# A fused deformable-convolution and graph-attention kernel: another order for the pair stage's lead-in, its gathers and its matmuls

## The chip, the cores and the metric

The kernel runs on one core of a Trainium2 chip. The metric is device time in microseconds (us), the median of the runs. The engines are PE (matrix multiply, with its weight loads shown apart as PEld), DVE (vector), ACT (scalar, activation functions), POOL (GpSimd, which here issues the gathers) and SP (which issues the plain DMAs). Each runs its own list of instructions in order, and they meet at semaphores.

## The reference

The input is four images of 128 channels and 32 x 32 pixels: 4096 tokens of 128 values. A deformable convolution is added to it, then a block on tokens: a graph attention with 4 heads scores 4 experts for each token, and the two best experts' outputs are added.

```
x = x + dcnv2(_ln_c(x))                          # sampled 3x3 convolution
t = tokens(x);  n = _ln_t(t)
h = (n @ W_gat).reshape(M, HEADS, NUM_EXPERTS)
a_src = (h * att_src).sum(-1);  a_dst = (h * att_dst).sum(-1)
e  = leaky_relu(a_src[src] + a_dst[dst], 0.2)    # 524288 drawn edges and self loops
ee = exp(e - e_max[dst])                         # softmax over the edges of a dst
agg = segment_sum(h[src] * alpha[:, :, None], dst) + b_gat
scores = layernorm(agg, ln_gamma, ln_beta).reshape(M, HEADS, NUM_EXPERTS).mean(1)
topk_s, topk_i = top_k(scores, 2);  w = softmax(topk_s)
out = sum_e gate_e * (gelu(n @ W1[e] + b1[e]) @ W2[e] + b2[e])
t = t + out
```

The indices are drawn over 32768 nodes. Those at or past 4096 are clipped when gathered, and edges whose dst is past the end drop out of the sums; few edges are left with both ends inside.

## The kernel before

**Sampling, 0 to about 495 us.** For each of NT = 32 tiles of 128 tokens, POOL issues nine gathers (line 496), ACT and DVE scale the corners (907, 1156), PE turns them (629) and multiplies (640). Beside this DVE filters the edges: it keeps the largest keys of each segment of 256 by rounds of MAX8 and MATCH_REPLACE8 (`keep`), then of all segments (`pick_pairs`, lines 1268 and 1269, eight keys a round). PE and ACT compute expert outputs in units: 32 units (4 experts x 8 blocks of 512 tokens), each of them `up` (688, two matmuls), `hidden` on ACT (921, Gelu), `down` (701, 16 passes) and `outputs` on DVE (1201).

**The pair stage, about 546 to 663 us.** What is left of the edges, up to PC = 80 columns of 128 pairs, is worked on in NSUB = 8 steps of SUB = 10 columns. For a step:

- POOL gathers the source rows, one DMA of 128 rows for a column (line 516), into one of GOT = 3 buffers. The buffer is free again when `pair_used` is raised by `weighted`. From column LEAD = 25 on, each gather also waits until PE has summed the column 25 back (`spread_used`).
- SP broadcasts the low digits of dst (`digits_in`, 410), DVE turns them into one-hots (`turned_digits`, 1373), and PE picks the dst logits with them (`dst_logits`, 780, 20 passes into banks 2, 3 and 7).
- DVE: `dst_sums` (1360, 1362) reads those banks; a last instruction (1363) raises `dst_read`, which the next `dst_logits` but one waits for. `hots` (1314) makes the group one-hots, `logits` the exponents' arguments (it needs the step's gathers), ACT the exponential (968), `weighted` (1327) the messages, and `spreads` (1334, 1335) two operands for each column.
- PE: `add_pairs` (791) adds each column into banks 0 and 1, four passes for a column.

DVE's order in step p: columns 0-1, `hots` and `dst_sums` of step p + 1, `turned_digits(p + 2)`, columns 2-4, `logits(p + 1)`, columns 5-6, `weighted(p + 1)`, `outputs` of the unit before, columns 7-9. PE's: the step's unit `up`, columns 0-4, `dst_logits(p + 2)`, columns 5-6, `down`, columns 7-9. PAIR_UNIT = 24 says which unit stands in step 0, so that units 24 to 31 fill the eight steps.

**The lead-in between them, about 495 to 546 us.** OWN = 56 of the pairs' columns come from each partition's own keys. The keys of rounds OWN to PICKED are sent to 32 partitions (`rest`, SP line 407), sorted there by twelve more rounds of `pick_pairs` and sent back (`pairs2`, 426), which gives the other 24 columns, needed from step 5 on. Meanwhile the last image's tokens are normed, turned and projected; `token_rows(3)` (1220 to 1224) writes rows that SP stores to DRAM (`rows(3)`, 394 and 395) and that every gather of the pair stage needs (`rows_out`). All orders here are written out by hand in the code, engine by engine.

## Time and profile before

| | us |
|---|---|
| median of 3 runs | 705.23 (704.62 to 706.15) |
| the profiled execution's own time | 705.23 |
| its span, first to last instruction | 703.5 |
| PE busy | 544.7 (77%) |
| DVE busy | 537.5 (76%) |
| POOL busy | 412.8 (59%) |
| ACT busy | 380.6 (54%) |
| granted PE clock, mean share of full speed | 0.868 |

Busy time is a sum over stages with different limits, so it doesn't tell what a change in one place is worth. The chain of waits does: it is followed back from the last instruction to what released each step. A line's number is the line of the kernel before; "issue" and "remote" at a wait mean that the profile shows nothing that the engine waited for.

### The profile page before, as it was taken

How to read it: one execution, taken by the hardware profiler on the slowest of the kernel's cores; microseconds unless marked ns; L12 is line 12 of the kernel's file. 1: busy time of each engine (PE TensorE's matmuls, PEld its weight loads, DVE VectorE, ACT ScalarE, POOL GpSimd, SP SyncE). 2: the span in 40 equal slices, each digit the busy share in tenths (PEclk: the TensorE clock that was granted, in tenths of full speed). 3: DMA queues.
4: the chain of work that ended last, by engine and by line, in shares of the span. 5: the costliest groups of instructions: out<-in, count | busy, mean ns of one | idle time of the engine just before them, and what ended most of it. 6: DMA issues, size and time to landing. Idle time of an engine off the chain costs nothing.

```text
span 703.5 us, 11085 instructions
## 1 busy us (share of the span) xinstructions
PE 544.7 (77%) x3723; PEld 467.6 (66%) x3723; DVE 537.5 (76%) x1617; ACT 380.6 (54%) x1023; POOL 412.8 (59%) x435
## 2 busy tenths in 40 slices
PE   6466878786679789797798898979955489998625
PEld 4364867676668679686686687758744378888624
DVE  6775799987996677875776787768954599967897
ACT  4364849766558566675575675756501222233137
POOL 2275657667677667676776766765037466663032
PEclk8668989998888799899998989989967599999959
DMA  8666757565565575565666556555031082100003
GB/s 257 198 195 179 230 162 224 169 188 170 169 193 167 166 199 170 178 191 153 183 151 211 171 145 180 169 146 142 1 69 29 8 12 61 28 9 5 2 1 119
DMA packets 58197, 94.97 MB, mean 135 GB/s; under 512 B 21916, under 2 KB 36892, under 8 KB 58140
## 3 DMA queue, kind: packets, MB, share of 16 engines
q0 software_dynamic: 25600, 76.50, 37.8%
q1 hardware_dynamic: 32540, 17.75, 11.1%
q8 instruction: 30, 0.49, 0.3%
q14 instruction: 27, 0.22, 0.1%
HBM read 87.49 MB, written 6.71 MB: 134 GB/s over the span
## 4 chain that ended last, share of the span: by engine, by line
PE 57%; DVE 17%; issue 10%; ACT 6%; POOL 4%; another core or an unknown queue 3%; DMA 2%; SPq 0%; DVEq 0%; POOLq 0%
PE bank L629 16%; PE bank L640 8%; PE bank L688 8%; PE bank L791 7%; PE bank L701 7%; POOL arena L496 4%; PE bank L660 4%; PE bank L591 3%; PE bank L780 2%; ACT arena L907 2%; ACT arena L1000 2%; DVE arena L1156 1%; DVE padded L1258 1%; DMA arena<-cells,idx_i 1%
## 5 line engine op out<-in xcount | busy, mean ns | idle before, releaser
L496 POOL DMA_INDIRECT arena<-cells,idx_i x288 | 317.2, 1102 | 162.3 <-issue 73.5
L907 ACT ACTIVATE arena<-arena,corner_w 128x128 f32<-128x128 f32 x672 | 206.9, 393 | 36.7 <-DMA arena<-cells,idx_i 30.0
L629 PE MATMUL bank<-ident,arena 128*128 128x128 f32 x1152 | 166.6, 296 | 62.0 <-issue 29.3
L629 PEld LDWEIGHTS bank<-ident,arena 128*128 128x128 f32 x1152 | 145.4, 154 | 95.3 <-issue 84.0
L516 POOL DMA_INDIRECT padded<-src_rows,pk_src x80 | 79.1, 988 | 51.8 <-PE bank L791 20.9
L1156 DVE TENSOR_TENSOR arena<-arena,corner_w 128x640 f32<-128x640 f32 x96 | 79.0, 823 | 33.8 <-DMA arena<-cells,idx_i 28.5
L915 ACT COPY scratch<-bank 128x384 f32<-128x384 f32 x96 | 45.6, 475 | 107.0 <-remote 64.9
L640 PE MATMUL bank<-dcnw_sb,scratch 128*128 128x128 f32 x576 | 93.4, 298 | 10.6 <-issue 10.5
L921 ACT ACTIVATE scratch<-bank,b_sb 128x512 f32<-128x512 f32 x64 | 44.0, 690 | 92.6 <-PE bank L688 47.4
L640 PEld LDWEIGHTS bank<-dcnw_sb,scratch 128*128 128x128 f32 x576 | 82.4, 212 | 14.5 <-issue 14.2
L688 PE MATMUL bank<-chan,w_sb 128*128 128x512 f32 x128 | 75.3, 683 | 7.5 <-issue 7.4
L791 PE MATMUL bank<-scratch,arena 128*128 128x120 f32 (+8 forms) x320 | 62.9, 347 | 12.8 <-issue 8.1
L701 PE MATMUL bank<-w_sb,scratch 128*128 128x128 f32 x512 | 66.4, 283 | 5.0 <-issue 5.0
L791 PEld LDWEIGHTS bank<-scratch,arena 128*128 128x128 f32 x320 | 53.9, 198 | 22.8 <-issue 14.2
L701 PEld LDWEIGHTS bank<-w_sb,scratch 128*128 128x128 f32 x512 | 63.9, 200 | 6.1 <-issue 5.8
L1258 DVE TENSOR_TENSOR padded<-lanes,kept_lohi 128x3584 bf16<-128x3584 bf16 x32 | 65.0, 2030 | 1.1
L1242 DVE MAX8 kept<-keys 128x8 f32<-128x256 f32 x128 | 54.5, 426 | 3.2
L660 PE MATMUL bank<-padded 128*128 128x128 bf16 x448 | 37.6, 238 | 13.1 <-issue 13.1
L1244 DVE MATCH_REPLACE8 keys<-kept,keys 128x256 f32<-128x256 f32 x112 | 45.8, 409 | 0.0
L660 PEld LDWEIGHTS bank<-padded 128*128 128x128 bf16 x448 | 32.5, 108 | 19.1 <-issue 17.8
L688 PEld LDWEIGHTS bank<-chan,w_sb 128*128 128x128 f32 x128 | 23.2, 211 | 16.2 <-issue 15.8
L591 PE MATMUL bank<-padded,offw_sb 128*96 128x272 f32 x96 | 29.7, 453 | 1.6 <-issue 0.9
(259 smaller groups left out, 629.9 us busy)
## 6 DMA issues: line engine op xcount, KB each, us to landing
arena<-cells,idx_i POOLq DMA_INDIRECT x288
scratch<-in_L_ffn_edge_index_dram SPq DMA_DIRECT2D x32, 128.0 KB
padded<-lo_rows SPq DMA_DIRECT2D x8, 320.0 KB
chan<-in_x_dram SPq DMA_DIRECT2D x4, 512.0 KB, 5.3
cells<-n_tok SPq DMA_DIRECT2D x4, 512.0 KB, 4.0
out_dram<-chan SPq DMA_DIRECT2D x8, 256.0 KB, 2.0
cells<-n_tok SPq DMA_DIRECT2D x4, 448.0 KB, 4.8
padded<-src_rows,pk_src POOLq DMA_INDIRECT x80
```

The source lines that it names most:

```text
L496: nc.gpsimd.indirect_dma_start(cell[:, u, k, :, :].rearrange("p c f -> p (c f)"), None, squares[t // TB], bass.IndirectOffsetOnAxis(ap=idx ...
L516: nc.gpsimd.indirect_dma_start(src_got[:, u, c, :], None, src_rows[:, :], bass.IndirectOffsetOnAxis(ap=pk_src[:, j:j + 1], axis=0)).then_i ...
L629: mm = nc.tensor.matmul(banks[m % 2][:, j * P:(j + 1) * P], cell[:, t % 2, 3 * g + j, c, :], ident[:, :], is_transpose=True, start=(c == 0 ...
L640: mm = nc.tensor.matmul(banks[2 + t % 2][:, 0:C], samp[:, t % 2, k, :], dcnw_sb[:, k, :], start=(k == 0), stop=(k == K - 1))
L660: mm = nc.tensor.matmul(hist, both[0], both[1], start=(c == 0), stop=(c == CAP // 2 - 1))
L688: nc.tensor.matmul(banks[4 + f][:, :], w1_sb[:, e, f * P:(f + 1) * P], chan[:, s * 512:(s + 1) * 512], start=True, stop=True).then_inc(up_ ...
L701: mm = nc.tensor.matmul(banks[6][:, q * C:(q + 1) * C], hid[:, (n % 2) * NF + f, q * P:(q + 1) * P], w2_sb[:, e, f, :], start=(f == 0), st ...
L791: mm = nc.tensor.matmul(sum_part[q][:, lo * VAL:hi * VAL], code_hot[:, r, q * P:(q + 1) * P], spread[:, r, 0:hi - lo, :], start=False, sto ...
L907: ins = nc.scalar.activation(cell[:, u, k, c, :], cell[:, u, k, c, :], ACT.Copy, scale=corner_w[:, t, k, c:c + 1])
L1156: V.tensor_tensor(spots, spots, weights.unsqueeze(2).to_broadcast([P, CORNERS - BY_ACT, C]), ALU.mult)\
L1242: done(V.max(top, ka))
L1258: ins = V.tensor_tensor(onehots[:, h, :, :].rearrange("p c (j f) -> p c j f", f=4), lanes[:, :, :].unsqueeze(1).to_broadcast([P, CAP, LO / ...
```

## The change

It makes five edits, all from the last sixth of the sampling stage on.

1. POOL: the wait on `spread_used` from column LEAD on goes; only `pair_used`, once in ten gathers, holds them.
2. SP: `rows(3)` is issued right after `rows(2)`, ahead of the digits and of `rest`; the `rest` DMAs come after `digits_in(1)`. `rest` and `rest_top` lie in `arena`, not in `scratch`.
3. `dst_read` and its DVE instruction go. `dst_logits(p)` waits for `pair_lg` >= p, which `logits(p - 1)` raises, later on DVE than `dst_sums(p - 1)`. In the loop PE takes `dst_logits(p + 1)` at the head of step p, and DVE takes `turned_digits` after `weighted`.
4. PAIR_UNIT is 25: one unit more stands ahead of the loop, step 7 has none.
5. DVE's lead-in: two of the six rounds OWN to PICKED stay ahead of `token_rows(3)` and four go behind `turned_digits(0)`; rounds of the rest are split 5 and 7 (before 3, 3 and 6); `hots(1)` moves into step 0. On PE `down(19)` stands ahead of the last convolution matmul, and `down(20)` ahead of the last turns.

```diff
-        rest = scratch[0:32, NSC - 4 * (PICKED - OWN) - REST - 8:NSC - REST - 8]
-        rest_top = scratch[0:32, NSC - REST - 8:NSC]
+        rest = arena[0:32, at:at + 4 * (PICKED - OWN)]
+        at += 4 * (PICKED - OWN)
+        rest_top = arena[0:32, at:at + REST + 8]
-        PAIR_UNIT = 24
+        PAIR_UNIT = 25
-        LEAD = 25
...
-            rows(2)
-            sp.wait_ge(picked, 1)
-            for q in range(4):
-                n = PICKED - OWN
-                sp.dma_start(rest[:, q * n:(q + 1) * n], pairs2[32 * q:32 * q + 32, OWN:PICKED]).then_inc(rest_in, 16)
+            for b in range(2, B):
+                rows(b)
...
             digits_in(0)
-            rows(3)
             digits_in(1)
+            sp.wait_ge(picked, 1)
+            for q in range(4):
+                n = PICKED - OWN
+                sp.dma_start(rest[:, q * n:(q + 1) * n], pairs2[32 * q:32 * q + 32, OWN:PICKED]).then_inc(rest_in, 16)
...
                     j = p * SUB + c
-                    if j >= LEAD:
-                        pool.wait_ge(spread_used, NR + j - LEAD + 1)
...
                 if p == 0:
                     pe.wait_ge(last_read, 1)
                 else:
-                    pe.wait_ge(dst_read, p)
+                    pe.wait_ge(pair_lg, p)
...
-            down(n0 + 1)
-            dst_logits(0)
+            down(n0 + 2)
             up(n0 + 3, 0)
             up(n0 + 3, 1)
-            down(n0 + 2)
-            dst_logits(1)
+            dst_logits(0)
             down(n0 + 3)
+            up(n0 + 4, 0)
+            up(n0 + 4, 1)
+            down(n0 + 4)
             for p in range(NSUB):
                 n = PAIR_UNIT + p
-                up(n, 0)
-                up(n, 1)
+                if p < NSUB - 1:
+                    dst_logits(p + 1)
+                if n < UNITS:
+                    up(n, 0)
+                    up(n, 1)
                 for e in range(NE):
-                    if e == 2 and p < NSUB - 2:
-                        dst_logits(p + 2)
-                    if e == 3:
+                    if e == 3 and n < UNITS:
                         down(n)
...
-            pick_pairs(pairs2, pairs1[:, :], OWN, PICKED - OWN, True)
-            outputs(n0)
+            outputs(n0)
+            pick_pairs(pairs2, pairs1[:, :], OWN, 16, False)
             token_rows(B - 1, 3)
...
+            outputs(n0 + 1)
             turned_digits(0)
-            ve.wait_ge(rest_in, 64)
-            pick_pairs(rest_top, rest, 0, 24, False)
+            pick_pairs(pairs2, pairs1[:, :], OWN + 16, PICKED - OWN - 16, True)
...
+            ve.wait_ge(rest_in, 64)
+            pick_pairs(rest_top, rest, 0, 40, False)
+            outputs(n0 + 3)
+            ve.wait_ge(amax_done, 1)
             dst_sums(0, 0)
-            outputs(n0 + 2)
-            hots(1, 1)
-            pick_pairs(rest_top, rest, 48, 48, True)
+            pick_pairs(rest_top, rest, 40, 56, True)
```

On POOL, where the pair stage's gathers stand, before (each row is a gather of one column; the first waits for the stored rows and the indices):

```order
L516 DMA padded<-src_rows,pk_src 128x24 [waits pair_idx_ready,rows_out]
L516 DMA padded<-src_rows,pk_src 128x24 x24
L516 DMA padded<-src_rows,pk_src 128x24 [waits spread_used] x5
L516 DMA padded<-src_rows,pk_src 128x24 [waits spread_used,pair_used]
L516 DMA padded<-src_rows,pk_src 128x24 [waits spread_used] x9
```

and now:

```order
L513 DMA padded<-src_rows,pk_src 128x24 [waits pair_idx_ready,rows_out]
L513 DMA padded<-src_rows,pk_src 128x24 x29
L513 DMA padded<-src_rows,pk_src 128x24 [waits pair_used]
L513 DMA padded<-src_rows,pk_src 128x24 x9
L513 DMA padded<-src_rows,pk_src 128x24 [waits pair_used]
```

The first wait of a gather for pair work moves from the 26th to the 31st, and later ones stand at every tenth.

On PE, from the stored rows' last use to the first pair columns, before (L701 is `down`, L688 `up`, L780 `dst_logits`, L791 `add_pairs`):

```order
L765 MATMUL bank<-trow,last_row 128x24 [waits rows_ready]
L701 MATMUL bank<-w_sb,scratch 128x128 [waits y_ready,hid_ready]
...
L780 MATMUL bank<-a_dst_heads,chan 128x64 [waits last_read,lo_ready]
...
L688 MATMUL bank<-chan,w_sb 128x512 [waits hid_ready,t_copied] x2
L701 MATMUL bank<-w_sb,scratch 128x128 [waits y_ready,hid_ready]
...
L780 MATMUL bank<-a_dst_heads,chan 128x96 [waits dst_read,lo_ready]
...
L688 MATMUL bank<-chan,w_sb 128x512 [waits hid_ready,t_copied] x2
L791 MATMUL bank<-scratch,arena 128x120 [waits spread_ready]
```

and now:

```order
L762 MATMUL bank<-trow,last_row 128x24 [waits rows_ready]
L698 MATMUL bank<-w_sb,scratch 128x128 [waits y_ready,hid_ready]
...
L685 MATMUL bank<-chan,w_sb 128x512 [waits hid_ready,t_copied] x2
L777 MATMUL bank<-a_dst_heads,chan 128x64 [waits last_read,lo_ready]
...
L698 MATMUL bank<-w_sb,scratch 128x128 [waits y_ready,hid_ready]
...
L777 MATMUL bank<-a_dst_heads,chan 128x96 [waits pair_lg,lo_ready]
...
L685 MATMUL bank<-chan,w_sb 128x512 [waits hid_ready,t_copied] x2
L788 MATMUL bank<-scratch,arena 128x120 [waits spread_ready]
```

`dst_logits` of step 1 now waits for `logits(0)` of DVE and stands right ahead of the loop's first `up`.

## Rows read from the trace of the kernel before

**Rows 1.** By stretch: length; busy PE, PEld, DVE, ACT, POOL; PEclk; DMA; GB/s

```profile
532.00:546.00 14.00, 5.74 (x26) 3.47 (x24) 7.19 (x31) 1.49 (x2) 10.65 (x12) 0.75 0.20 35
546.00:558.00 12.00, 3.74 (x9) 2.00 (x8) 4.21 (x13) 1.93 (x4) 5.46 (x7) 0.50 0.06 5
...
603.00:623.00 20.00, 20.00 (x114) 17.34 (x113) 17.02 (x56) 7.52 (x9) 13.93 (x15) 1.00 0.15 22
623.00:643.00 20.00, 17.04 (x108) 15.74 (x108) 13.52 (x45) 4.18 (x5) 12.00 (x13) 1.00 0.10 9
```

**Rows 2.** The chain of waits, 500 to 704 us: start, length, what

```profile
576.96 2.22 PE bank L780 x20
...
580.81 1.78 PE bank L701 x16
...
585.03 1.72 PE bank L688 x4
...
661.55 1.35 PE bank L791 x12
```

**Rows 3.** Timeline of DVE, lead-in: start, length, instruction, [idle before <-releaser]

```profile
501.04 0.42 DVE L1268 MAX8 pairs<-pairs 128x8 f32<-128x256 f32 x1
...
502.02 0.43 DVE L1268 MAX8 pairs<-pairs 128x8 f32<-128x256 f32 x1
...
508.90 0.15 DVE L1224 COPY act_gate<-ident 128x1 f32<-128x1 f32 x1
...
516.71 0.89 DVE L1373 TENSOR_SCALAR chan<-padded,part_f 128x1280 f32<-128x1280 bf16 x1 [7.03 <-DMA padded<-lo_rows]
...
524.90 0.42 DVE L1360 TENSOR_TENSOR arena<-bank,scratch 128x256 f32<-128x256 f32 x1
...
527.37 0.15 DVE L1363 COPY act_gate<-ident 128x1 f32<-128x1 f32 x1
...
532.22 0.40 DVE L1314 TENSOR_TENSOR scratch<-iota_f,pk_hi 128x240 f32<-128x240 f32 x1
...
532.84 0.35 DVE L1268 MAX8 scratch<-scratch 32x8 f32<-32x192 f32 x1
...
533.67 0.35 DVE L1268 MAX8 scratch<-scratch 32x8 f32<-32x192 f32 x1
```

**Rows 4.** Timeline of DVE, 538 to 558 us

```profile
538.78 0.20 DVE L1319 TENSOR_TENSOR padded<-padded 128x40 f32<-128x40 f32 x1
...
541.68 0.29 DVE L1321 SCALAR_TENSOR_TENSOR padded<-padded 128x80 f32<-128x80 f32 x1 [2.59 <-issue]
543.10 0.20 DVE L1323 TENSOR_TENSOR padded<-padded 128x40 f32<-128x40 f32 x1 [1.12 <-DVE padded L1321]
544.77 0.37 DVE L1327 TENSOR_TENSOR scratch<-padded 128x200 f32<-128x200 f32 x1 [1.47 <-issue]
...
553.67 0.55 DVE L1362 TENSOR_REDUCE padded<-arena 128x16 f32<-128x384 f32 x1 [5.98 <-remote]
555.89 0.56 DVE L1360 TENSOR_TENSOR arena<-bank,scratch 128x384 f32<-128x384 f32 x1 [1.67 <-remote]
```

**Rows 5.** Timeline of SP's queue, lead-in

```profile
507.90 2.51 SPq L407 DMA_DIRECT2D scratch<-pairs  x4
510.46 1.47 SPq L416 DMA_DIRECT2D lo_rows<-lo_digits  x1
...
513.48 0.43 SPq L394 DMA_DIRECT2D src_rows<-trow  x1
```

**Rows 6.** Timeline of POOL, the pair stage's gathers

```profile
520.05 1.19 POOL L516 DMA_INDIRECT padded<-src_rows,pk_src  x1 [10.02 <-DMA dst_rows<-a_dst]
...
550.46 0.95 POOL L516 DMA_INDIRECT padded<-src_rows,pk_src  x1 [0.30 <-issue]
556.42 0.95 POOL L516 DMA_INDIRECT padded<-src_rows,pk_src  x1 [5.02 <-PE bank L791]
```

**Rows 7.** Groups of instructions by line and shape, DVE, 545 to 663 us

```profile
L1334 DVE TENSOR_SCALAR arena<-iota_f,pk_code 128x256 f32<-128x256 f32 x80 | 29.9, 374 | 0.0
```

More of the change, by code:

```diff
@@ L756, in _ @@
             mm.then_inc(spread_used, NR)
+            down(n0 + 1)
             up(n0 + 2, 0)
@@ L1492, in _ @@
             V.tensor_copy(hist_sb[LO:P, :], hist_acc[LO:P, LO:2 * LO]).then_inc(hist_copied, 1)
+            outputs(n0 - 1)
+            residual(NT - 1)
+            token_scale(B - 1)
+            hots(0, 0)
             token_inverse(B - 1)
@@ L1541, in _ @@
                     weighted(p + 1, 1 - u)
-                outputs(PAIR_UNIT + p - 1)
+                if p < NSUB - 2:
+                    turned_digits(p + 2)
+                spreads(p, u, 3)
                 if p == 0:
```

47 lines of the change are left out of this document (17 added, 30 removed).

## The prediction, on record before the changed kernel ran

> **What bounds the kernel now.** I read the chain of waits first, then busy time by stretch, then the timelines of DVE, SP and POOL where the change works. The sampling stage ends at about 495 us and the change leaves its order alone up to the last six groups, so I cost only what comes behind. There are three parts there. From 585.03 to 662.9 us the chain is PE alone, `up`, `add_pairs`, `dst_logits`, `down`, with hardly a gap [rows 2]: PE is busy 20.00 of 20 us from 603 to 623 [rows 1]. The engine that sets the end of the pair stage is PE, and a microsecond of matmul taken out of the loop's last six steps is a microsecond won. From about 546 to 585 us DVE leads and PE waits for its columns. Ahead of it, in the lead-in from 500 to 546 us, the chain lies on DVE and on the digits that it needs: DVE stands idle for 7.03 us until the first broadcast lands, at 516.7 [rows 3], then sorts, and reaches `logits(0)` at 538.78 [rows 4].
>
> One thing in the trace matters more than any order. From 539 to 558 us all three compute engines crawl, though nothing that the profile names holds them. DVE waits 2.59, 1.12, 1.47, 5.98 and 1.67 us between instructions that follow one another [rows 4], 12.8 us out of 19.0 (538.9 to 557.9); PE is busy for 3.74 us of the 12 from 546 to 558 [rows 1]. Over the same time POOL issues gathers at a steady pace, 25 of them one behind the other from 520.05 to 551.4 us, and then stops, because column 26 waits for PE (5.02 us, [rows 6]). The crawl begins some 15 us after POOL starts and ends some 5 us after it stops. The granted clock is 0.50 there [rows 1], that is 1.2 GHz, but that can't stretch a wait between two DVE instructions. I take the stream of gathers as the likeliest cause. That is a correlation in one trace: what the two share is not visible.
>
> **The change part by part.** The sum is made against the profiled execution, 705.23 us, of which 703.5 is its span. It equals the median of the runs.
>
> *The last groups of sampling and the projection.* On DVE the key turning and eight of the 56 picks' rounds move by one group each; corners there wait for gathers anyhow, so this costs nothing while the ACT scaling beside it is the later one. `token_rows(3)` depends on a chain in which the last convolution matmul now stands behind `down(19)`, 1.78 us [rows 2], and `residual` behind the histogram copies; in return `down(20)` no longer stands between the turns and the projection, 1.8 us. I take the two as equal: the rows are ready at 508.9 to 509.1, as now [rows 3]. Bounds are -1 and +2 us.
>
> *SP.* Now four `rest` issues (2.51 us) come first, then the digits' store at 510.46, and `rows(3)` waits behind it until 513.48 [rows 5]. With the new order `rows(3)` takes its two issues, an estimate of 1.0 us from the 0.43 us of the first [rows 5], from 509.1, and the store is issued at 510.1, 0.3 us earlier. From its issue to the digits' landing it is 6.25 us (510.46 to 516.71), so they land at 516.4. The gathers can begin once the rows have landed. They start at 520.05 now, 6.6 us after 513.48, with two broadcasts in flight beside them; from 509.1, and with less beside, that is 512.5 to 515.7. So POOL starts 4.4 to 7.5 us sooner. By itself that saves nothing, since DVE comes to `logits(0)` at 538.78, behind ten gathers and their landing (520.05 + 12.5 us).
>
> *DVE up to `logits(0)`.* A round on 256 keys is 0.98 us (501.04 to 502.02) and one on the 192 of the rest 0.83 us (532.84 to 533.67) [rows 3]. From 516.4: `turned_digits(0)` 0.9, four large rounds and the last MAX8 4.35, the marks for lost pairs 0.5, so the keys are picked at 522.1, which was 507.8. `outputs` and `turned_digits(1)` are hidden: `rest` takes SP 2.5 us to issue and I give it 2 us to land, 526.7. Five small rounds 4.15, `outputs` 0.6, `dst_sums(0)` 2.6 (524.90 to 527.5, [rows 3]), seven rounds and a MAX8 6.2, marks 0.6: `logits(0)` at 540.8. That is **+2.0 us** on the path. PE's part hides behind it: `dst_logits(0)` waits for `last_read`, at 522.4, and even with `down(23)` it is done before 530.
>
> *`hots(1)`* moves behind that point, onto DVE's path in step 0: 0.6 us (532.22 to 532.84, [rows 3]). **+0.6 us.** What it left was a place where DVE had stood idle anyway.
>
> *`dst_logits` and `dst_read`.* `pair_lg` >= p is raised a step ahead of the need for p >= 2, so the wait is free; for p = 1 it holds PE until 541.6, when PE has nothing else to do than unit 25. What is queued behind it is `up(25)` and the columns. DVE asks for step 1's dst logits only after two columns and `hots(1)`, some 2 us later, and they take 2.2 us in three parts, the first after 0.9: nothing is lost. In the loop the same reading now starts only when PE has finished the step before, so DVE can't run more than two columns ahead at that point. While PE is the bound this costs DVE waits that nobody pays for. The dropped copy saves 0.15 us a step on DVE, nothing on PE.
>
> *PE's loop.* One unit less, 1.72 + 1.78 = 3.5 us [rows 2]; one `dst_logits` more, that of step 1, 2.22 us [rows 2]. While PE is the bound that is **-1.3 us**. Cover for the unit taken forward is the lead-in, where PE waits 8 us and more for DVE. If DVE rather than PE were the bound in the middle of the loop, this term would be nought; if the extra `dst_logits` falls into the part where DVE leads, it would be -3.5.
>
> *The gathers' stream.* This is the term that decides. POOL may now issue 30 gathers, not 25, before any of them waits, and `pair_used` for the next ten is raised by `weighted(0)`, which DVE reaches about when the 30th is out. Five more are 6.25 us of stream, at 1.25 us each (520.05 to 550.46 is 24 of them, [rows 6]). At the share of time that DVE lost in the crawl, 12.8 of 19.0, they cost **+4.2 us**. The ends lie far apart. Downward the whole 12.8 us may go, since the stream starts sooner and DVE and PE still wait for digits and keys in its first part; upward the next ten gathers follow with no gap, another 12.5 us at the same share, +8.5.
>
> The sum is 2.0 + 0.6 - 1.3 + 4.2 = +5.5 us, so 710.7 us.
>
> **Rivals.** *Faster: the crawl shrinks.* Its first 15 us, in which nothing slowed, may be counted in work rather than time; or the stream now lies beside the wait for the digits (to 516.4) and PE's wait for `last_read` (to 522.4), and its end comes sooner. For it speaks that POOL starts 4 to 7 us earlier, against it that its end does so only if it stops after 25. With half of the 12.8 us gone, 2.0 + 0.6 - 1.3 - 6.4 = -5.1, or 700.1 us. It decides if more than 1.5 us of the crawl goes.
>
> *No link.* The crawl has another cause and comes in the same size: +1.3 us, 706.5 us, hardly to be told from no change. The edits then do what they say, and the lead-in and loop trade.
>
> *The stream never breaks.* POOL goes through forty or fifty gathers, since slow engines still raise `pair_used` in time: 5.5 + 8.5 = +14.0, 719.2 us. In the loop bursts of ten come where shorter ones stood; PE is short of 3.0 us from 623 to 643 even now [rows 1], which may be a small case of the same.
>
> *Contention of DVE and POOL.* The 80 TENSOR_SCALAR of the columns take 374 ns in the mean [rows 7]; if the gathers collided with all of them and each took 0.18 us more, DVE would do 14.4 us more, of which I count half on the path, as PE bounds the other half: 1.3 + 7.2 = +8.5, 713.7 us. The Trainium skill's page "SBUF — State Buffer", section "Who interferes with whom", states that DVE in its two-port modes and GpSimd share a port pair, held for a whole instruction by whoever comes first. No row here shows a TENSOR_SCALAR of the columns held up for long, and the number of gathers stays 80, which speaks against more collisions.
>
> **How the numbers follow.** Forecast 710.7 us: 0.43. Shrinking crawl, 700.1: 0.20. No link, 706.5: 0.15. Unbroken stream, 719.2: 0.15. Contention, 713.7: 0.07. A difference of 0.2%, 1.4 us, is about what a measurement can tell from no change. Faster by more has the second case and little else, 0.21; within it most of the third, 0.14; slower the rest, 0.65. The range reaches from 699 to 721: it takes in the second case's centre and the fourth's, and leaves out the ends at which the crawl goes wholly (693.7) or grows beyond ten gathers. The likeliest side alone would be 706.7 to 721.
>
> **What would show it.** First gather of the pair stage at 512.5 to 515.7 us, and 30 or more at 1.25 us. `logits(0)` at about 541 if no crawl reaches that far, later by what it costs. DVE's waits with "issue" or "remote" between 530 and 570, added up: over 13 us for the forecast, about 13 for no link, under 7 for the faster rival, over 20 for the unbroken stream. In the loop PE should stay the chain from about step 2, with `up` pairs in seven of the eight steps, and DVE should wait for `dst_logits` at each step. The prediction is wrong if the crawl isn't where POOL streams, or if the digits, not the sorting, end the lead-in later than 516.4 us.

## The result: 39 us slower in the profiled execution, with a stop of 24.7 us in its chain

| | before | after |
|---|---|---|
| median, us | 704.92 (703.91 to 706.15) | 744.51 (741.27 to 811.16) |
| ratio, 95% interval | | 1.0515 (1.0469 to 1.0562) |
| the profiled execution's own time, us | 705.23 | 744.2 |
| its span, us | 703.5 | 742.4 |
| granted PE clock, mean | 0.868 | 0.862 |
| first gather of the pair stage | 520.05 | 508.39 |
| last column added, us | 662.9 | 701.4 |

(The median of after includes one execution of 811 us, in a disturbed state; the ratio is of undisturbed ones alone and comes to some 36 us.) The forecast was 710.7 us with a range of 699 to 721. The sign was right; the size was missed by 34 us. The first gather's place is no effect of the change by itself: the five traces in which the order of before ran, with the edits of this study, have it at 504.0 to 520.1 us, thirteen with the new order at 502.0 to 515.9. What lies behind the pair stage has kept its length: 703.5 - 662.9 = 40.6 us before, 742.4 - 701.4 = 41.0 after. The whole loss is in the pair stage and its lead-in. Line numbers are those of the kernel that ran: in after L513 is the gather, L788 `add_pairs`, L698 `down`, L1200 `outputs`, L920 `hidden`, L1326 `weighted` and L1378 what raises `pair_used`.

The windows of after, ten microseconds each, as those of [rows 1] (busy us of each engine, number of instructions, granted PE clock, DMA share, GB/s):

```profile
520.00:530.00 10.00, 7.07 (x28) 5.55 (x27) 3.78 (x15) 0.00 (x0) 7.54 (x8) 0.72 0.20 45
530.00:540.00 10.00, 0.00 (x0) 0.00 (x0) 0.00 (x0) 0.00 (x0) 7.56 (x8) 0.62 0.10 10
540.00:550.00 10.00, 0.00 (x0) 0.00 (x0) 0.00 (x0) 0.00 (x0) 4.72 (x5) 0.50 0.07 7
550.00:560.00 10.00, 3.78 (x16) 3.48 (x16) 8.29 (x29) 2.55 (x3) 0.00 (x0) 0.67 0.00 1
...
580.00:590.00 10.00, 2.54 (x6) 2.02 (x7) 2.54 (x11) 0.00 (x0) 6.08 (x7) 0.50 0.74 16
610.00:620.00 10.00, 3.51 (x13) 2.52 (x12) 5.46 (x15) 2.55 (x3) 3.36 (x4) 0.71 0.06 6
```

For twenty microseconds PE, DVE and ACT execute nothing at all, and POOL issues gathers as if nothing were the matter, until its thirty are out at 546.20 us. What the kernel before showed as a crawl (PE busy for 3.74 of 12 us, [rows 1]) is here a full stop. DVE's timeline on either side of it, and the first and last gathers of POOL beside it:

```profile
525.85 0.33 DVE L1268 MATCH_REPLACE8 arena<-arena 32x192 f32<-32x192 f32 x1
551.02 0.69 DVE L1200 TENSOR_TENSOR arena<-bank,b_sb 128x512 f32<-128x512 f32 x1 [24.84 <-remote]
```

```profile
508.39 1.19 POOL L513 DMA_INDIRECT padded<-src_rows,pk_src  x1 [3.50 <-DMA dst_rows<-a_dst]
...
545.26 0.94 POOL L513 DMA_INDIRECT padded<-src_rows,pk_src  x1 [0.30 <-issue]
562.44 1.00 POOL L513 DMA_INDIRECT padded<-src_rows,pk_src  x1 [16.23 <-DVE act_gate L1378]
601.97 0.94 POOL L513 DMA_INDIRECT padded<-src_rows,pk_src  x1 [14.07 <-DVE act_gate L1378]
622.98 1.34 POOL L513 DMA_INDIRECT padded<-src_rows,pk_src  x1 [8.71 <-DVE act_gate L1378]
```

DVE stops 17.8 us after the first gather (526.18 - 508.39) and goes on 4.8 us after the end of the thirtieth (551.02 - 546.20). What PE and ACT do on either side shows what they stand at:

```profile
521.31 3.73 PE L698 MATMUL bank<-w_sb,scratch 128*128 128x128 f32 x16
524.83 2.24 PE L685 MATMUL bank<-chan,w_sb 128*128 128x512 f32 x4
552.31 3.78 PE L698 MATMUL bank<-w_sb,scratch 128*128 128x128 f32 x16 [25.24 <-ACT scratch L920]
```

```profile
550.99 1.27 ACT L920 ACTIVATE scratch<-bank,b_sb 128x512 f32<-128x512 f32 x2 [35.26 <-remote]
```

DVE stands before `outputs`, which waits for a `down` of PE, and that had ended at 525.04. ACT, idle since 515.73, stands before the `hidden` of an `up` (L685) that PE had ended at 527.07, and PE waits for ACT. So DVE and ACT each stand at a wait for another engine's signal whose cause lay behind them, and start 24 us late. Whether the signal or the start is late, the trace doesn't tell. It isn't signals between engines alone: in the crawl of before DVE waits 1.12 us for its own result [rows 4]. Nothing speaks for instructions that were late to load: the trace's instruction queues moved no packet between 521 and 551 us, and the next one came at 552.0, when DVE and ACT ran again.

The chain of waits has the stop as one piece, and its smaller kin in the loop:

```profile
526.18 24.74 another core or an unknown queue
...
607.43 3.10 another core or an unknown queue
611.90 3.62 another core or an unknown queue
634.43 3.08 another core or an unknown queue x2
653.88 3.20 another core or an unknown queue
658.18 1.03 another core or an unknown queue
```

In after POOL's gathers come in 30, then 20, then three times ten without a break, where those of before came in 25 and then in tens and fewer. Each unbroken row has its stall: beside the 20 (562 to 588 us) PE gets one matmul through each 1.4 us, with no releaser named. (The store of two-byte packets that is treated below is issued at 577.45, in the same stretch; PE's gaps begin ahead of it, at 575.62.) PE's timeline there:

```profile
581.70 0.42 PE L788 MATMUL bank<-scratch,arena 128*128 128x160 f32 x1 [1.70 <-issue]
583.10 0.42 PE L788 MATMUL bank<-scratch,arena 128*128 128x160 f32 x1 [0.98 <-issue]
584.52 0.43 PE L788 MATMUL bank<-scratch,arena 128*128 128x160 f32 x1 [1.01 <-issue]
585.94 0.43 PE L788 MATMUL bank<-scratch,arena 128*128 128x160 f32 x1 [0.99 <-issue]
```

One number serves for all comparisons below, the **common standstill**: the time in which none of PE, DVE and ACT executes anything, in gaps over 0.35 us, from the first gather of the pair stage to the last matmul. I added it up from the timelines of the three engines. It is 12.2 us before and 36.9 after, 24.7 us more; the rest of the 39 us isn't in common standstill, and stretches as the one just shown, in which the engines crawl, are what I take for most of it.

Standstill isn't the same as time lost, though, because the kernel before crawls too. DVE's `weighted` of steps 1 and 5, before and then after, tells where the loss arises:

```profile
562.00 0.35 DVE L1327 TENSOR_TENSOR scratch<-padded 128x200 f32<-128x200 f32 x1
619.96 0.37 DVE L1327 TENSOR_TENSOR scratch<-padded 128x200 f32<-128x200 f32 x1 [2.47 <-issue]
```

```profile
571.19 0.35 DVE L1326 TENSOR_TENSOR scratch<-padded 128x200 f32<-128x200 f32 x1
664.22 0.36 DVE L1326 TENSOR_TENSOR scratch<-padded 128x200 f32<-128x200 f32 x1
```

With the great stop behind it, after is only 9.2 us later than before. By step 5 it is 44.3 us later, and at the last column 38.5. So the greater part of the loss comes behind the stop, beside the row of 20 and the rows of ten.

### The profile page after: what moved, and what is told of

Same layout as the page of the kernel before. It is cut to its first block, busy times and chain, and to the rows that moved or that the text cites. A ratio compares the mean times of both kernels' runs of the same rounds, so it can differ in the third digit from the quotient of the medians.

```text
span 742.4 us, 11079 instructions
## 1 busy us (share of the span) xinstructions
PE 551.0 (74%) x3723; PEld 472.0 (64%) x3723; DVE 535.5 (72%) x1609; ACT 378.4 (51%) x1022; POOL 407.1 (55%) x435
## 4 chain that ended last, share of the span: by engine, by line
PE 43%; DVE 19%; issue 13%; POOL 8%; another core or an unknown queue 8%; ACT 5%; DMA 2%; SPq 0%; DVEq 0%
PE bank L626 11%; POOL arena L495 8%; PE bank L788 7%; PE bank L637 5%; PE bank L698 5%; PE bank L685 4%; PE bank L588 3%; PE bank L657 2%; PE bank L777 2%; ACT arena L906 2%; DVE arena L1155 1%; DVE padded L1257 1%; ACT arena L999 1%; PE bank L567 1%
## 5 line engine op out<-in xcount | busy, mean ns | idle before, releaser
L495 POOL DMA_INDIRECT arena<-cells,idx_i x288 | 313.0, 1087 | 158.4 <-issue 74.3
L626 PE MATMUL bank<-ident,arena 128*128 128x128 f32 x1152 | 161.9, 292 | 54.6 <-issue 33.5
L626 PEld LDWEIGHTS bank<-ident,arena 128*128 128x128 f32 x1152 | 141.6, 151 | 88.5 <-issue 76.3
L513 POOL DMA_INDIRECT padded<-src_rows,pk_src x80 | 78.0, 975 | 74.5 <-DVE act_gate L1378 48.1
L920 ACT ACTIVATE scratch<-bank,b_sb 128x512 f32<-128x512 f32 x64 | 43.6, 689 | 139.2 <-remote 81.8
L698 PE MATMUL bank<-w_sb,scratch 128*128 128x128 f32 x512 | 70.9, 296 | 28.3 <-ACT scratch L920 25.4
L788 PE MATMUL bank<-scratch,arena 128*128 128x120 f32 (+8 forms) x320 | 69.3, 367 | 27.5 <-DVE scratch L1334 16.1
L698 PEld LDWEIGHTS bank<-w_sb,scratch 128*128 128x128 f32 x512 | 67.6, 211 | 30.6 <-ACT scratch L920 26.4
L788 PEld LDWEIGHTS bank<-scratch,arena 128*128 128x128 f32 x320 | 57.4, 206 | 39.0 <-DVE scratch L1334 18.3
L685 PE MATMUL bank<-chan,w_sb 128*128 128x512 f32 x128 | 70.0, 640 | 1.3 <-issue 1.3
L1359 DVE TENSOR_TENSOR arena<-bank,scratch 128x384 f32<-128x384 f32 (+12 forms) x24 | 11.0, 460 | 36.8 <-PE bank L777 21.4
L1200 DVE TENSOR_TENSOR arena<-bank,b_sb 128x512 f32<-128x512 f32 x24 | 16.4, 685 | 29.3 <-remote 24.8
```

The lines of the kernel that those rows point to most:

```text
L495: nc.gpsimd.indirect_dma_start(cell[:, u, k, :, :].rearrange("p c f -> p (c f)"), None, squares[t // TB], bass.IndirectOffsetOnAxis(ap=idx ...
L513: nc.gpsimd.indirect_dma_start(src_got[:, u, c, :], None, src_rows[:, :], bass.IndirectOffsetOnAxis(ap=pk_src[:, j:j + 1], axis=0)).then_i ...
L626: mm = nc.tensor.matmul(banks[m % 2][:, j * P:(j + 1) * P], cell[:, t % 2, 3 * g + j, c, :], ident[:, :], is_transpose=True, start=(c == 0 ...
L685: nc.tensor.matmul(banks[4 + f][:, :], w1_sb[:, e, f * P:(f + 1) * P], chan[:, s * 512:(s + 1) * 512], start=True, stop=True).then_inc(up_ ...
L698: mm = nc.tensor.matmul(banks[6][:, q * C:(q + 1) * C], hid[:, (n % 2) * NF + f, q * P:(q + 1) * P], w2_sb[:, e, f, :], start=(f == 0), st ...
L788: mm = nc.tensor.matmul(sum_part[q][:, lo * VAL:hi * VAL], code_hot[:, r, q * P:(q + 1) * P], spread[:, r, 0:hi - lo, :], start=False, sto ...
```

## Experiments

Eighteen kernels ran, in five groups on several chips. The kernel before took 694 to 703 us there, on three chips (705 in the runs above), so only ratios to it within a group are compared; between groups a per cent is not sure. The ratios that the argument compares most, sorted by what was done to the gathers (the others stand with their runs):

| gathers in the pair stage | order of before | order of after |
|---|---|---|
| wait for used columns, lead 25 | 1 (before) | 1.021 (e1) |
| no such wait | 1.027 (e2) | 1.052 (after) |
| pause after each ten | 1.012 (e5, with lead 25) | 1.013 (e4), 0.999 (e6, with lead 25) |
| 1.77 us each for the first 30 | 1.010 (e10, with lead 25) | 1.034 (e11), 1.007 (e9, with lead 25) |

### One part undone, one part alone

> The changed kernel with one thing undone: a gather j >= 25 again waits until column j - 25 has been used. Theory (the unbroken stream of gathers freezes the other engines): POOL now stops after 25 gathers, at 508.4 + 31 = 539 us, the freeze that lasted from 526.2 to 551.1 us is shorter, and the later bursts of ten break up, so their stalls (3.10, 3.62, 3.08, 3.20 us and more) mostly go. Most of the 39 us comes back: 705 to 722 us. Rival (the new order of SP, DVE and PE is what costs it, or the earlier start of the stream by itself): the first 25 gathers come as fast as in the changed kernel, so the freeze stays whole and the time stays at 735 to 746 us.

```diff
                 for c in range(SUB):
                     j = p * SUB + c
+                    if j >= 25:
+                        pool.wait_ge(spread_used, NR + j - 25 + 1)
```

709.7 us against 694.2, ratio 1.0211 (1.0133 to 1.0290). The stop starts 17.6 us after the first gather (507.29) and is as complete as in after while it lasts, but it is 6.8 us shorter, as POOL stops after 25 (the common standstill is 18.2 us):

```profile
524.84 17.95 another core or an unknown queue
```

> The kernel before with only the gathers' wait for used columns taken away. Theory (unbroken stream): 30 gathers instead of 25 from 520 us, then bursts of ten: the waits of 12.8 us between 539 and 558 grow to 20 us and more, and stalls come beside each later burst: 720 to 745 us. Rival (the new order is what costs it): 703 to 708 us, as before.

```diff
-                    if j >= LEAD:
-                        pool.wait_ge(spread_used, NR + j - LEAD + 1)
```

717.8 us, ratio 1.0270 (1.0160 to 1.0380). Forty gathers now come without a break (506.87 to 556.95), as `weighted(0)`, at 530.6, frees the first buffer before thirty are out. DVE's waits without a releaser begin at 525.4, 18.6 us after the first gather, and the chain has, on ACT,

```profile
531.90 31.61 another core or an unknown queue
```

So taking the wait away costs 2.7% in the old order and 3.0% in the new one (1.0515 / 1.0211). This is the larger half of the loss. The other half, 2.1%, is the rest of the change while a stream of 25 still runs unbroken.

> The changed kernel with the gathers held to 18 ahead of the columns used. Theory (unbroken stream, counted in gathers since its start): POOL stops after 18 gathers, at 508.4 + 22.5 = 531 us, some 5 us after the place where the freeze began in the changed kernel (14 to 15 gathers in), so at most a few us of stall are left, and the time falls below the kernel before: 692 to 702 us. Rival (new order): 735 to 746 us. Between: if the later steps wait for gathers that are now issued too late, DVE waits for them at each step and the time is 705 to 715 us.

The same edit as in the first, with 18 for 25. Ratio 1.0485 (1.0412 to 1.0558), far from what the theory said. The stop did shrink, to 8.22 us from 527.21, 17.6 us after the first gather at 509.62. But now DVE waits for gathers. Its waits, longest sum first (total, times, longest):

```profile
DVE padded L1320 <- DMA padded<-src_rows,pk_src: 30.1, 7, 10.0
DVE arena L1361 <- PE bank L779: 10.2, 5, 4.5
DVE arena L1202 <- remote: 8.3, 1, 8.3
```

The longest, 10.0 us, stands behind the store of small packets treated below; the others are gathers issued too late. A lead cut short is no cure: the 9.7 us that it saves in the stop against e1 come back threefold in waits for data, of which e1 has none to speak of.

### Is it gathers, their rate, or a busy POOL?

> The changed kernel where POOL waits after each ten gathers until these ten have landed, and goes on at once. The number of gathers issued ahead stays as in the changed kernel, the stream only gets short pauses. Theory A (something fills up while the gathers come back to back, and needs a pause to empty): two pauses of 2 to 5 us in the first thirty shrink the freeze by half or more, 710 to 730 us. Theory B (the mere amount of gathers on the way beside the other engines' work counts): the freeze of 25 us stays, 735 to 750 us.

```diff
+                if p > 0:
+                    pool.wait_ge(pair_in[(p - 1) % GOT], 16 * SUB * ((p - 1) // GOT + 1))
                 for c in range(SUB):
```

703.1 us, ratio 1.0130 (1.0048 to 1.0212). By the ratios three quarters of the loss go with pauses of mostly 1.7 to 2.6 us, although POOL still may issue thirty gathers and more ahead. The windows where after showed zeros:

```profile
530.00:540.00 10.00, 7.00 (x32) 5.88 (x32) 6.05 (x22) 1.52 (x2) 6.82 (x7) 0.69 0.23 44
540.00:550.00 10.00, 7.12 (x35) 6.84 (x36) 8.96 (x41) 4.18 (x5) 5.96 (x7) 0.66 0.08 8
```

The common standstill is 7.1 us. So it isn't the number of gathers issued ahead; it is their coming without a pause.

> The changed kernel with a memset of 128 x 512 numbers on POOL, waited for, ahead of each of the 80 gathers of the pair stage: POOL works without a break, but a gather comes each 1.9 to 2.5 us instead of each 1.25. Theory (the rate of gathers counts): the stretch without PE, DVE and ACT is gone or under 5 us. Rival (a POOL that is busy for long is what stops the others): the stall grows, as POOL is now busy for 60 us in a row. The time isn't the question; if gathers come every 2.3 us, 80 take 184 us, and POOL ends later than the columns can wait for: 710 to 750 us.

```diff
                     j = p * SUB + c
+                    nc.gpsimd.memset(pace[:, :], 0.0).then_inc(paced, 1)
+                    pool.wait_ge(paced, j + 1)
                     nc.gpsimd.indirect_dma_start(
```

Ratio 1.0200 (1.0119 to 1.0281), common standstill 14.4 us, against the 5 or less expected, but none of it in the first 36 us. POOL is busier than ever, and the others work:

```profile
530.00:540.00 10.00, 5.16 (x25) 3.38 (x23) 9.21 (x33) 2.66 (x3) 8.37 (x13) 0.84 0.07 8
540.00:550.00 10.00, 8.48 (x44) 7.29 (x44) 8.77 (x27) 4.18 (x5) 8.64 (x12) 0.73 0.17 42
```

A busy POOL stops nobody; gathers at 1.25 us do, gathers at 1.77 don't. Of what is left, the gap of 7.8 us at 570 lies in a wait of DVE for gathers to land (21.1 us in all, the longest 9.0); I come back to it.

> The changed kernel with a memset of 128 x 2 numbers ahead of each gather of the pair stage: an estimate of 1.4 to 1.5 us for a gather instead of 1.25 (no pause) or 1.77 (the large memset). If something fills at the rate of the gathers and empties at a steady rate, the onset, 18 us at 1.25 us a gather and none in 56 us at 1.77, moves out: a freeze that begins 25 us or more after the first gather and is shorter, ratio 1.01 to 1.035. If a threshold between 1.25 and 1.4 is all there is, there is no freeze, 0.99 to 1.01. If only long pauses help, the freeze stays at 18 us, 1.045 or more.

The same with a tile of 128 x 2: a gather each 1.34 us. Ratio 1.0234 (1.0188 to 1.0279), standstill 7.8 us in 14 gaps, none over 1.3. The engines don't stop, they crawl, from 21 us after the first gather (524.05, first gather 503.16) on. PE beside POOL's gathers, which start at 555.0, 556.34, 557.68, 559.02 and 560.36:

```profile
555.41 0.89 PE L793 MATMUL bank<-scratch,arena 128*128 128x160 f32 x2 [0.80 <-issue]
556.81 0.96 PE L793 MATMUL bank<-scratch,arena 128*128 128x160 f32 x3 [0.51 <-issue]
558.30 0.87 PE L793 MATMUL bank<-scratch,arena 128*128 128x160 f32 x2 [0.53 <-issue]
559.71 0.69 PE L793 MATMUL bank<-scratch,arena 128*128 128x160 f32 x2 [0.54 <-issue]
```

Two or three matmuls get through for each gather. None of the three expectations was met as written: onset hardly later, but no full stop. It would fit something that the gathers fill and that empties at a steady pace: with 1.25 us a gather it stays full and lets nobody in; with 1.34 a little room comes free behind each; with 1.77 it never fills; ten gathers and a pause of some 2 us, 1.5 us a gather in the mean, nearly never. That is a picture, not a finding; no run looked at such a thing.

> The changed kernel where each of the first 30 gathers of the pair stage fetches 64 rows instead of 128 (the other half of src_got is set to zero, so half of the pairs of these columns carry no message). Same number of gathers, half the DMA packets. Theory A (packets, or the work per row, fill something): the freeze of 24 us is gone or starts twice as late, and the time falls by 15 to 30 us against the changed kernel, 1.01 to 1.03 of before. Theory B (the number of gather instructions counts): the freeze still begins some 14 gathers in and ends about 5 us after the last; it is shorter only as far as a gather of 64 rows is shorter for POOL.

```diff
+                    n = 64 if p < GOT else P
                     nc.gpsimd.indirect_dma_start(
-                        src_got[:, u, c, :], None, src_rows[:, :],
-                        bass.IndirectOffsetOnAxis(ap=pk_src[:, j:j + 1], axis=0)).then_inc(pair_in[u], 16)
+                        src_got[0:n, u, c, :], None, src_rows[:, :],
+                        bass.IndirectOffsetOnAxis(ap=pk_src[0:n, j:j + 1], axis=0)).then_inc(pair_in[u], 16)
```

Ratio 1.0702 (1.0598 to 1.0807) from two runs, standstill 37.9 us; why it is slower than after isn't settled, and 5.6 us may be its later first gather, which waits for a memset. Theory B. Half the rows leave 1.21 us a gather and half the traffic or a little more (5 GB/s in these windows, 10 and 7 in after), and the same stop from 17.1 us after the first gather (513.97):

```profile
531.03 25.50 another core or an unknown queue
```

```profile
530.00:540.00 10.00, 2.83 (x8) 1.28 (x7) 0.96 (x4) 0.00 (x0) 7.40 (x9) 0.84 0.07 5
540.00:550.00 10.00, 0.00 (x0) 0.00 (x0) 0.00 (x0) 0.00 (x0) 7.42 (x9) 0.50 0.05 5
```

So it is neither the bytes nor the packets, as far as halving both shows; what stayed the same is the number and the pace of the gathers that POOL issues.

> The changed kernel without the first 30 gathers of the pair stage (src_got is set to zero by POOL once instead, so the pairs of the first 30 columns carry no messages; all other work stays). Theory (the gathers, and nothing else of the new order, stop the engines): the freeze of 24 us in the lead-in is gone, the later bursts of ten stay with their few us: 0.985 to 1.005 of before, against 1.05. Rival (the lead-in stalls by itself, for instance on code or on semaphores): a standstill of over 10 us is left between 525 and 560 us, 1.02 or more.

```diff
+            nc.gpsimd.memset(src_got[:, :, :, :], 0.0).then_inc(paced, 1)
             for p in range(NSUB):
...
+                if p < GOT:
+                    continue
                 for c in range(SUB):
```

717.5 us, ratio 1.0213 (1.0128 to 1.0298). The stop of the lead-in is gone, with the new order left as it is:

```profile
530.00:540.00 10.00, 6.29 (x31) 4.67 (x30) 9.23 (x33) 2.66 (x3) 0.00 (x0) 0.84 0.04 9
540.00:550.00 10.00, 6.63 (x23) 5.40 (x24) 8.65 (x32) 1.79 (x3) 4.22 (x4) 0.52 0.16 39
```

but the next twenty gathers (544.9 to 571; the store of small packets is issued at 557.5 beside them) make a crawl of their own, and a row of ten a gap of 4.3 us. Against after, the first thirty gathers are worth 3.0% (1.0515 / 1.0213), some 21 us. Against before that is no share of the loss, as before pays for its own 25: with no gather before 544.9, this kernel is still 2.1% slower. What is left is the later rows without a break, as I take it, and my expectation of 1.005 at most had them too cheap.

### The order, and the start

> The changed kernel with both the wait for used columns put back and the pause after each ten gathers. What then remains against the kernel before with the pause alone is the new order of SP, DVE and PE. Theory (the order is worth +1.3 us as in the prediction, the rest is stalls): the ratio to before is that of the other kernel with the pause, give or take 0.005. Rival (the new order costs by itself, as dst_logits now stands at the head of the step): it lies 0.015 or more above it. The changed kernel with the pause alone stood at 1.013.

> The kernel before with one addition: POOL waits after each ten gathers until they have landed. Theory (back-to-back gathers fill something that needs pauses to empty): in the profiled run of before all of PE, DVE and ACT stood still together for 12.1 us in the pair stage, most of it beside the 25 gathers; a pause after ten and twenty of them takes half of it or more: ratio to before 0.980 to 0.993. Rival (pauses only helped because the changed kernel issued 30 and more in a row): no change, 0.997 to 1.003, or slower where a gather comes later than DVE needs it.

The edits of e1 and e4 together in the changed kernel (e6): 0.9992 (0.9950 to 1.0033), standstill 4.6 us. The pause alone in the kernel before (e5): 1.0120 (1.0045 to 1.0195), although the standstill falls to 5.5. Neither theory was met. In e5 the pause costs more than it wins, as POOL once waits long for a landing:

```profile
564.58 0.94 POOL L518 DMA_INDIRECT padded<-src_rows,pk_src  x1 [13.12 <-DMA padded<-src_rows,pk_src]
```

With the wait and the pause in both, the new order measured 1.3% faster than the old one, on the same chip. That isn't a clean price of the order: the 13.12 us stand behind the store of small packets of the next section, issued at 544.5 there, and the longest such wait of e6 is 5.86 us. What the pair does show is that with a tamed stream the new order is no slower than the kernel before. So the other half of the loss isn't the order's own price, but what comes of it together with a stream that runs unbroken.

> The changed kernel with the wait for used columns back and the first gather held until last_read is raised, at about 522 us instead of 508: the stream then starts where it does in the kernel before. Theory (the early start puts the freeze on the lead-in's sorting and makes it complete): the freeze begins at 540 us, beside dst_sums and the first columns, as in the kernel before, and the ratio to before falls from 1.021 to 1.00 to 1.01. Rival (the order of PE and DVE turns it into a loss wherever the stream stands): 1.018 or more. Since DVE now waits for the first ten gathers (522 + 12.5 + 2 = 537 us, a little before logits(0) without a freeze), the late start itself costs little.

e1 with `pool.wait_ge(last_read, 1)` ahead of the first gather. Ratio 1.0198 (1.0109 to 1.0287), not told from e1. The start moved to 521.0, the stop became a crawl from 537.6 on (9.8 us of standstill, 18.2 in e1), and the time stayed. The profiled run was the shortest of its four (705.5 of 705.5 to 720.0), so the trace shows less than the ratio does. My theory that the early start makes the difference falls; which of the order's edits does isn't settled.

### The late landing, and the fastest version

> The changed kernel with the wait for used columns back, and the memset of 128 x 512 on POOL ahead of the first 30 gathers alone, which makes 1.77 us of a gather's 1.25 in the lead-in and leaves the rest of the stage as it is. Theory (the rate of gathers counts, and the order edits are nearly neutral): no freeze in the lead-in, which cost 16.8 us of standstill with the same wait and no memset; ratio to before 0.975 to 0.995. Rival (the order edits or the early start cost by themselves): 1.01 to 1.02, as with the wait alone.

> The kernel before with the same memset ahead of its first 30 gathers. Theory: the 12.1 us of common standstill in its pair stage shrink to 4 or less; ratio 0.982 to 0.992. Rival (gathers now come too late for logits(0) and (1), as the stream starts late here, 10 gathers take 17.7 us instead of 12.5): no gain, 0.998 to 1.01.

> The changed kernel with the memset ahead of its first 30 gathers and no wait put back. Theory: the freeze of 24 us in the lead-in goes; the bursts of ten and twenty later stay with their stalls of some 10 us in all: ratio 1.00 to 1.02. Rival (the later bursts cost more once the first is tamed, since POOL then goes through 40 or 50 gathers unbroken): 1.03 or more.

The memset of e7 for j < 30 alone. e9: 1.0067 (1.0030 to 1.0103). e10: 1.0100 (1.0057 to 1.0143). e11: 1.0337 (1.0262 to 1.0412). In e9 and e11 nothing stands still for over 0.4 us in the first 50 us, yet none of the three beats the kernel before. In e10 it is the rival's case in part: of 21.8 us for which DVE waits for gathers, 12.2 are gathers that come too late, and 9.6 stand behind the store named below. In e11 thirty gathers at 1.25 us follow (557.5 to 595.6), with two gaps of 4.4 and 4.3 us, at 586.0 and 591.7; DVE stands without a releaser from 577.3, 20 us into the row, PE from 584.2. One gap is in both e9 (8.0 us at 565) and e11 (10.0 at 558), and it is something else. DVE's longest waits in e9:

```profile
DVE padded L1325 <- DMA padded<-src_rows,pk_src: 12.4, 2, 10.5
DVE arena L1366 <- PE bank L784: 9.9, 5, 3.3
```

At 553 us SP stores the digits of the last 30 columns, turned, as 3840 packets of two bytes, and behind it a gather takes 10.75 us to land. The Trainium skill's page "DMA: Bandwidth & Descriptors", section "Specifications", has writes below 512 bytes go as read-modify-write; that agrees with packets that are far costlier than their bytes (in after the DMA engines are busy for 0.74 of the time at 16 GB/s from 580 to 590 us, beside this store, and for 0.20 at 42 GB/s from 560 to 570), and no run here shows the mechanism itself.

> The changed kernel with the wait for used columns back and the memset of 128 x 512 ahead of gathers 8 to 23 only, so that gather 29 is out some 7 us earlier than with the memset ahead of all thirty (1.007 of before, 10.4 us of standstill, 8.0 of it a wait for gathers to land behind a store of two-byte packets). Theory: 8 gathers in a row don't yet stop anything, the slower 16 don't either, and more gathers have landed when the store comes: 0.99 to 1.00. Rival (the wait behind the store stays as it is): 1.005 to 1.01.

> The same, with the one store of 30 columns of digits (3840 two-byte packets, after which gathers land some 15 us late) replaced by three stores of ten columns, each a step ahead of its use. Theory (the rest of the loss is gathers that land behind the store): no wait for gathers over 3 us is left, 0.975 to 0.992 of before. Rival (the packets cost the same wherever they stand): as the run without the split.

e14: 1.0129 (1.0032 to 1.0227). e15, the store cut in three:

```diff
+                if p >= early:
+                    c = slice(p * SUB, (p + 1) * SUB)
+                    sp.dma_start(lo_rows[c].rearrange("c p -> p c"), pk_lo[:, c],
+                                 allow_slow_non_contiguous=True).then_inc(lo_out, 16)
```

1.0199 (1.0117 to 1.0280). Both rivals, e14 a little above its own. In e15, behind 1280 small packets, DVE already stands in the chain behind a landing of 17.29 us from 561 us (17.12 in e14), and the second store has its own stall of 6.02 us at 603: as far as these two runs show, the price hangs on there being such a store, not on its length. The next pair takes it out altogether.

> The changed kernel with the wait for used columns, the pause after each ten gathers, and the last 30 columns of digits turned by PE in step 1 and stored as 30 rows of 256 bytes instead of 3840 packets of two bytes. Without the last edit it stood at 0.999 of before. Theory (gathers that land 10 us and more late behind the small packets are what is left of the loss in the lead-in's end): no landing takes over 3 us, and 0.980 to 0.992 of before. Rival (the late landing comes from the gathers themselves): 0.997 to 1.003.

> The kernel before with the same turned digits and nothing else. There the gathers run 25 columns ahead when the store comes, so DVE hardly waits for their landing, and the stalls beside the first 25 gathers stay. Theory: 0.993 to 1.000 of before. Rival (the packets slow all engines' waits in the loop's first steps, not only the gathers): 0.98 to 0.99.

```diff
+                    if p == 1 and e == 3:
+                        pe.wait_ge(pair_idx_ready, 2)
+                        nc.tensor.transpose(banks[4][0:PC - early, 0:P], pk_lo_f[:, early:PC],
+                                            ident[:, :]).then_inc(digits_turned, 1)
...
-            sp.dma_start(lo_rows[early * SUB:PC].rearrange("c p -> p c"), pk_lo[:, early * SUB:PC],
-                         allow_slow_non_contiguous=True).then_inc(lo_out, 16)
+                    sp.dma_start(lo_rows[early * SUB:PC], lo_late[0:PC - early * SUB, :]).then_inc(lo_out, 16)
```

e17: 0.9938 (0.9892 to 0.9983), standstill 3.1 us. It is the fastest version of this study, 5.5% under the changed kernel by the ratios, which are of different groups, and 0.6% under the kernel before, a small gain and less than the 0.8% expected at least. No wait for a gather stands among DVE's longest (nor did one in e6), and POOL's longest wait for a landing is 3.3 us; what is left is PE:

```profile
DVE arena L1371 <- PE bank L781: 15.6, 7, 3.9
DVE chan L1383 <- DMA padded<-lo_rows: 3.9, 1, 3.9
DVE arena L1371 <- remote: 3.5, 2, 3.2
```

e18: 1.0011 (0.9977 to 1.0045), no change: with 25 gathers ahead the late landing was hidden in the kernel before, and its crawl stays (6.3 and 6.1 us of waits without a releaser). Only with both, a tamed stream and no small packets, did the ratio fall clear of 1. That the second has a part in it isn't proved: e17 against e6 is 0.994 against 0.999 in different groups, and their intervals overlap.

## Why the prediction was wrong in size, point by point

- **The sampling's end and SP.** Rows were forecast ready at 508.9 to 509.1 (with bounds of -1 and +2 us); the store of the last rows goes out at 503.95, 5 us sooner. The first gather was forecast for 512.5 to 515.7 and came at 508.39; the digits for 516.4, and are turned at 511.70; the `rest` goes out at 517.52 where the keys were forecast picked at 522.1. The steps from one to the next held, the start was 5 us off, which is within what this start varies by from execution to execution (see the result). Take the stop of 24.84 us out of DVE's line and `logits(0)` would be at 560.50 - 24.84 = 535.7, not 540.8. The +2.0 was a -3 in this trace.
- **`dst_logits` without `dst_read`, PE's loop.** The forecast waits of DVE for `dst_logits` are there, 21.4 us in five, but "while PE is the bound" didn't hold: PE's share of the chain fell from 57% to 43%. The terms of +0.6 and -1.3 can't be read off this trace, as the stalls cover them; e6 at 0.999 says that the first three terms, +1.3 us together, are small once the stream is tamed, and no run prices them one by one.
- **The stream.** This is the step that failed: "Five more are 6.25 us of stream ... At the share of time that DVE lost in the crawl, 12.8 of 19.0, they cost +4.2 us." The link was right, and e2, e4 and e16 bore it out. The price was not. The share lost isn't a constant of 12.8 in 19.0: it was all of it here, from 17.8 us after the first gather to 4.8 us after the last, 24.7 us where I reckoned 12.8 + 4.2 = 17.0. Taking the wait away measured +2.7% in the old order (some 19 us) and 3.0% in the new (21 us), five times the +4.2. The prediction's "some 15 us" from POOL's start to the crawl was a misreading too: by its own rows it is 18.9 (520.05 to 538.9).
- **Where POOL breaks off.** I took it that after the thirtieth gather the buffers come free "about when the 30th is out", and priced what follows at nothing. But a stopped DVE frees no buffer: POOL stood for 16.23 us, then issued 20 in a row, then three tens, and each of these had its own stall. This term at nothing is the larger miss: after was 9.2 us behind at `weighted(1)` and 44.3 at `weighted(5)`. It looks like a loop, in which the stop makes the steps late and late steps let the gathers pile up for the next unbroken row; but e16, without the first thirty gathers and their stop, has the row of 20 and its crawl too.
- **The rivals.** *The crawl shrinks* was the wrong way round. *No link* is out by e4 and e16. *The stream never breaks* was the nearest in kind: 40 gathers without a break did come, in e2, though in after it was 30 and then 20; its price of +14.0 came from the same share and was too low for the same reason. *Contention of DVE and POOL*: the 80 TENSOR_SCALAR take 353 ns in the mean after, 374 before [rows 7]. By the Trainium skill's page "SBUF — State Buffer", section "Who interferes with whom", an instruction that is blocked by GpSimd at the shared port would have taken longer; the trace shows none of that in the mean.
- **The range.** It was built from the share alone. A crawl whose cause I called not visible should have had an upper end in which nothing runs while the stream lasts, from 18.9 us after the first gather to some 5 us after the thirtieth (an estimate of 24 us from the prediction's own rows, where before lost 12.8), and a price for each later row beside it. The range had neither.

## What to carry to other kernels

In this kernel a row of gathers issued by POOL at their full rate of one each 1.25 us was not free for the engines that have nothing to do with it. Before a wait is taken from such a stream, look at what it paces, and look for idle time beside it with "issue", "remote" or "unknown queue" as the releaser in two or more engines at once. Where such a crawl is in the trace of before, the stretch is a part of the kernel in which any more stream can cost its full length, and a pause after each ten gathers for their landing, with the lead kept long, is a cheap thing to try. It took three quarters of the loss back in the new order (e4) and cost 1.2% in the old one, where a landing came late (e5).

## What the runs showed of the hardware that was not expected

- In after, e1, e3 and e8, DVE stops 17.1 to 17.8 us after the first of a row of gathers at 1.21 to 1.25 us each, PE 0.9 to 1.8 us later (18.7 to 18.9 us after that gather), and with an idle ACT they go on 3 to 6 us after the last. These four stop at the same instructions, waits for another engine, so the figure is partly the program's. Elsewhere the first stall came 16.6 (e13), 18.6 (e2), 18.9 (before) and 20 to 27 us (e11) after the row's start, and beside later rows of ten and twenty within 14 us. Half the rows for a gather (e8) change nothing; 1.34 us for a gather turns the stop into a crawl (e12); 1.77 us avoids it for the first 36 us (e7); a pause of mostly 1.7 to 2.6 us after each ten leaves a gap of 3 us here and there (e4).
- What the engines share there stays open. POOL's gathers go on landing during the stop, so it isn't the data path as such, and no run looked into the queue itself. Every timed run has its span and clock on record, and it was not tried whether the stop would be there without such records.
- The Trainium skill's page "NOTIFIC — the notification-queue block", section "7.1 Overflow: three behaviours, one of which stalls the engine", describes a block that takes in every engine's trace records and can hold the engines back when it is full. No run here shows that it is the cause.
- A store of two-byte packets (3840 of them, or 1280) is followed by gathers that take 10 to 17 us to land (e5, e9, e14, e15).
